# Reordering the work of five engines in a transformer sandwich kernel

### What is the reference?

```python
def _L0_attn_ref(x, w_gate, w_up, w_down):
    K_FACTOR = 0.5
    s = jax.nn.silu(jnp.einsum('bsh,ih->bsi', x, w_gate))
    B, S, I = s.shape
    k = int(K_FACTOR * I)
    _, idx = jax.lax.top_k(-jnp.abs(s), k)
    ...
    flat = flat.at[rows, idx.reshape(B * S, k)].set(0.0)
    s = flat.reshape(B, S, I)
    s = s * jnp.einsum('bsh,ih->bsi', x, w_up)
    return jnp.einsum('bsi,hi->bsh', s, w_down)
...
x = x + _layernorm(_L0_attn_ref(_layernorm(x), L0_attn_w_gate, L0_attn_w_up, L0_attn_w_down))
x = x + _layernorm(_L0_ffn_ref(_layernorm(x), L0_ffn_weight, L0_ffn_weight_scale))
```

### Which lines change?

The calls in the lists of TensorE, ScalarE, VectorE and GpSimd are put in another order; each is still made once, with its own waits. Three waits of TensorE in the lists are new (`mT_lo_ready`, where a gate product comes ahead of the down products of an earlier tile) and one is gone (`xT_lo_ready`, 4). One allocation parameter, `dynamic_dma_scratch_size`, goes from 4096 to 1024. In the diff, cut to its core and with the common indentation taken off, the parts are, in this order: VectorE's start, its loop and its end, TensorE's start, its loop and its end, and the parameter.

```diff
@@ -571,14 +571,14 @@
     silu(i)
     magnitude(i)
     mT_high(i - 2, 0)
+    mT_high(i - 2, 1)
     count(i, 0)
-    mT_high(i - 2, 1)
+    mT_high(i - 2, 2)
     count(i, 1)
-    mT_high(i - 2, 2)
     count(i, 2)
-    x2T_high(i - 3)
     xT_high(i + 1)
     count(i, 3)
+    x2T_high(i - 3)
     count(i, 4)
     count(i, 5)
     count(i, 6)
@@ -595,10 +595,10 @@
...
 xT_low(1)
+move_threshold(0, 1)
 x_hat(2)
-move_threshold(0, 1)
+up_low(3)
 move_threshold(0, 2)
 scale_lin(0)
 down_low(0)
 move_threshold(0, 3)
+stats_in(3)
+down_low(1)
+move_threshold(0, 4)
 make_product(0)
-move_threshold(0, 4)
-down_low(1)
-scale_lin(1)
-stats_in(3)
 move_threshold(0, 5)
-xT_low(2)
 largest_below(0)
 settle(0)
...
+hand_over(1)
+move_threshold(2, 1)
+keep(1)
+move_threshold(2, 2)
+make_product(2)
+move_threshold(2, 3)
+stats_in(4)
 down_stats(0)
-move_threshold(2, 0)
-make_product(2)
+move_threshold(2, 4)
 centre_down(0)
-move_threshold(2, 1)
-stats_in(4)
-hand_over(1)
-move_threshold(2, 2)
-keep(1)
 first_residual(0)
-middle_stats(0)
-move_threshold(2, 3)
-lin_low(0)
-x_hat(4)
 second_centre(0)
-move_threshold(2, 4)
-mT_low(1, 0)
-lin_low(1)
-mT_low(1, 1)
 move_threshold(2, 5)
 largest_below(2)
 settle(2)
 start_threshold(3)
+mT_low(1, 0)
+scale_lin(2)
+x2T_low(0)
+move_threshold(3, 0)
+mT_low(1, 1)
 make_product(3)
+move_threshold(3, 1)
+mT_low(1, 2)
+x_hat(4)
 scale_lin(3)
-move_threshold(3, 0)
-x2T_low(0)
...
-    settle(i - 1)
+    if i + 2 < TILES:
+        stats_in(i + 2)
     down_stats(i - 3)
     linear_stats(i - 4)
+    settle(i - 1)
+    start_threshold(i)
+    mT_low(i - 2, 0)
+    linear_norm(i - 4)
+    mT_low(i - 2, 1)
     if i + 2 < TILES:
-        stats_in(i + 2)
-    start_threshold(i)
+        x_hat(i + 2)
+    move_threshold(i, 0)
     centre_down(i - 3)
     first_residual(i - 3)
-    mT_low(i - 2, 0)
-    mT_low(i - 2, 1)
-    move_threshold(i, 0)
-    second_centre(i - 3)
-    if i + 2 < TILES:
-        x_hat(i + 2)
     make_product(i)
     move_threshold(i, 1)
-    linear_norm(i - 4)
     middle_stats(i - 3)
     mT_low(i - 2, 2)
-    x2T_low(i - 3)
+    second_centre(i - 3)
     move_threshold(i, 2)
-    hand_over(i - 1)
     xT_low(i + 1)
     move_threshold(i, 3)
+    x2T_low(i - 3)
+    hand_over(i - 1)
+    move_threshold(i, 4)
     keep(i - 1)
-    move_threshold(i, 4)
     move_threshold(i, 5)
     largest_below(i)
 
+down_stats(TILES - 4)
...
-mT_low(TILES - 3, 1)
 hand_over(TILES - 2)
 move_threshold(TILES - 1, 1)
+keep(TILES - 2)
+mT_low(TILES - 3, 1)
+move_threshold(TILES - 1, 2)
 make_product(TILES - 1)
-move_threshold(TILES - 1, 2)
-keep(TILES - 2)
 move_threshold(TILES - 1, 3)
 x2T_low(TILES - 4)
-middle_stats(TILES - 4)
+mT_low(TILES - 3, 2)
 move_threshold(TILES - 1, 4)
-mT_low(TILES - 3, 2)
 mT_low(TILES - 2, 0)
+mT_low(TILES - 2, 1)
+down_stats(TILES - 3)
 move_threshold(TILES - 1, 5)
 largest_below(TILES - 1)
-mT_low(TILES - 2, 1)
 settle(TILES - 1)
 mT_low(TILES - 2, 2)
+centre_down(TILES - 3)
 hand_over(TILES - 1)
+first_residual(TILES - 3)
 keep(TILES - 1)
-down_stats(TILES - 3)
-centre_down(TILES - 3)
-first_residual(TILES - 3)
 second_centre(TILES - 3)
+down_stats(TILES - 2)
 mT_low(TILES - 1, 0)
-down_stats(TILES - 2)
+centre_down(TILES - 2)
 mT_low(TILES - 1, 1)
+linear_stats(TILES - 4)
 mT_low(TILES - 1, 2)
-centre_down(TILES - 2)
-x2T_low(TILES - 3)
+middle_stats(TILES - 3)
 first_residual(TILES - 2)
 second_centre(TILES - 2)
-middle_stats(TILES - 3)
 middle_stats(TILES - 2)
+x2T_low(TILES - 3)
+linear_norm(TILES - 4)
 down_stats(TILES - 1)
 centre_down(TILES - 1)
+x2T_low(TILES - 2)
 first_residual(TILES - 1)
-linear_stats(TILES - 4)
-x2T_low(TILES - 2)
+linear_stats(TILES - 3)
 second_centre(TILES - 1)
-linear_norm(TILES - 4)
-linear_stats(TILES - 3)
+middle_stats(TILES - 1)
+linear_norm(TILES - 3)
 last_x2T_low(0)
+linear_stats(TILES - 2)
 last_x2T_low(1)
-linear_norm(TILES - 3)
-linear_stats(TILES - 2)
-middle_stats(TILES - 1)
 linear_norm(TILES - 2)
 linear_stats(TILES - 1)
 centre_last()
@@ -1223,134 +1223,137 @@
...
+gate(2, 3)
 up(2, 1)
-up(2, 2)
 pe.wait_ge(silu_ready, 3)
 mT(0, 0)
 mT(0, 1)
+mT(0, 2)
+up(2, 2)
 up(2, 3)
 xT(3)
-mT(0, 2)
 pe.wait_ge(xT_lo_ready, 4)
 down(0, 0)
+pe.wait_ge(flag_read, 1)
+flag(1)
+pe.wait_ge(mT_lo_ready, 3)
+gate(3, 0)
 down(0, 1)
 down(0, 2)
-gate(3, 0)
 gate(3, 1)
 gate(3, 2)
-pe.wait_ge(flag_read, 1)
-flag(1)
 gate(3, 3)
 pe.wait_ge(product_ready, 3)
 up(3, 0)
+up(3, 1)
 pe.wait_ge(silu_ready, 4)
 mT(1, 0)
-up(3, 1)
 mT(1, 1)
+mT(1, 2)
 pe.wait_ge(flag_read, 2)
 x2T(0)
 up(3, 2)
 up(3, 3)
-mT(1, 2)
...
@@ -1363,20 +1366,20 @@
     up(i, 0)
     pe.wait_ge(silu_ready, i + 1)
     mT(i - 2, 0)
+    mT(i - 2, 1)
+    mT(i - 2, 2)
     up(i, 1)
-    mT(i - 2, 1)
     up(i, 2)
     up(i, 3)
-    mT(i - 2, 2)
     pe.wait_ge(down_read, i - 2)
     down(i - 2, 0)
     pe.wait_ge(product_ready, i + 1)
-    flag(i - 1)
     xT(i + 1)
+    down(i - 2, 1)
     pe.wait_ge(lin_read, i - 3)
     x2T(i - 3)
-    down(i - 2, 1)
     down(i - 2, 2)
+    flag(i - 1)
     linear(i - 3)
 
 gate(TILES - 1, 0)
...
 x2T(TILES - 4)
-pe.wait_ge(down_read, TILES - 3)
-down(TILES - 3, 0)
+down(TILES - 3, 1)
 pe.wait_ge(product_ready, TILES)
 mT(TILES - 2, 0)
-down(TILES - 3, 1)
 mT(TILES - 2, 1)
 down(TILES - 3, 2)
+down(TILES - 2, 0)
 mT(TILES - 2, 2)
-down(TILES - 2, 0)
+down(TILES - 2, 1)
 pe.wait_ge(x2T_lo_ready, TILES - 3)
 flag(TILES - 1)
-down(TILES - 2, 1)
+linear(TILES - 4)
+down(TILES - 2, 2)
 mT(TILES - 1, 0)
-down(TILES - 2, 2)
+pe.wait_ge(flag_read, TILES)
+x2T(TILES - 3)
 mT(TILES - 1, 1)
 mT(TILES - 1, 2)
-pe.wait_ge(flag_read, TILES)
-x2T(TILES - 3)
 pe.wait_ge(down_read, TILES - 2)
 down(TILES - 1, 0)
 down(TILES - 1, 1)
 down(TILES - 1, 2)
 x2T(TILES - 2)
-linear(TILES - 4)
 linear(TILES - 3)
+linear(TILES - 2)
 last_x2T(0)
 pe.wait_ge(down_read, TILES)
 last_x2T(1)
-linear(TILES - 2)
 last_linear(0)
 last_linear(1)
 
@@ -1435,7 +1438,7 @@
...
+       dynamic_dma_scratch_size=1024)
     x = np.asarray(L0_attn_x)
 
     arrays = {
...
```

More of the change, by code:

```diff
@@ L351, in _ @@
             rstd(ln_in, 4)
+            rstd(ln_in, 5)
+            rstd(ln_mlp, 1)
             middle_eps(0)
-            rstd(ln_mlp, 1)
             rstd(ln_lin, 0)
-            rstd(ln_in, 5)
+            second_residual(0)
+            rstd(ln_in, 6)
+            rstd(ln_in, 7)
             middle_eps(1)
-            rstd(ln_in, 6)
-            second_residual(0)
             rstd(ln_mlp, 2)
+            rstd(ln_lin, 1)
+            rstd(ln_mlp, 3)
             middle_eps(2)
-            rstd(ln_lin, 1)
-            rstd(ln_in, 7)
             second_residual(1)
-            rstd(ln_mlp, 3)
             rstd(ln_lin, 2)
+            middle_eps(3)
             second_residual(2)
-            middle_eps(3)
             rstd(ln_in, 8)
@@ L372, in _ @@
                 rstd(ln_lin, i - 4)
+                second_residual(i - 4)
+                middle_eps(i - 3)
                 if i + 2 < TILES:
                     rstd(ln_in, i + 2)
-                second_residual(i - 4)
-                middle_eps(i - 3)
+            rstd(ln_mlp, TILES - 4)
             rstd(ln_lin, TILES - 5)
-            rstd(ln_mlp, TILES - 4)
             second_residual(TILES - 5)
@@ L384, in _ @@
             middle_eps(TILES - 3)
+            rstd(ln_lin, TILES - 4)
+            rstd(ln_mlp, TILES - 1)
+            second_residual(TILES - 4)
             middle_eps(TILES - 2)
-            rstd(ln_mlp, TILES - 1)
-            rstd(ln_lin, TILES - 4)
-            second_residual(TILES - 4)
             rstd(ln_lin, TILES - 3)
@@ L469, in _ @@
             count(0, 1)
+            up_high(3)
             count(0, 2)
@@ L472, in _ @@
             count(0, 3)
-            xT_high(2)
             down_high(1)
             count(0, 4)
+            down_high(2)
             count(0, 5)
-            down_high(2)
             down_high(3)
+            down_high(4)
             silu(1)
+            count(0, 6)
             magnitude(1)
-            count(0, 6)
-            down_high(4)
+            xT_high(2)
+            count(1, 0)
             down_high(5)
+            count(1, 1)
             down_high(6)
+            count(1, 2)
             down_high(7)
-            count(1, 0)
+            count(1, 3)
+            count(1, 4)
+            silu(2)
+            count(1, 5)
+            mT_high(0, 0)
+            magnitude(2)
+            mT_high(0, 1)
             down_high(8)
[L488 to L491, removed]
+            xT_high(3)
+            count(1, 6)
+            mT_high(0, 2)
             down_high(9)
[L493 to L498, removed]
+            count(2, 0)
             down_high(10)
-            count(1, 6)
-            magnitude(2)
-            count(2, 0)
             count(2, 1)
@@ L505, in _ @@
             count(2, 2)
-            lin_high(1)
[L507 to L513, removed]
-            lin_high(2)
[L515 to L519, removed]
+            count(2, 3)
+            count(2, 4)
```

(247 more changed lines are left out.)

33 lines of the change are left out of this document (16 added, 17 removed).

### What did one profiled run look like?

One profiled execution on the slowest core, in us unless ns is written; L12 is line 12 of the kernel. 1 busy time (PEld: TensorE's weight loads), 2 busy tenths in 40 slices (PEclk: granted clock), 3 DMA queues, 4 the chain that ended last, 5 costly groups with the idle time before them and its releaser, 6 DMA issues.

```text
span 464.3 us, 6732 instructions
## 1 busy us (share of the span) xinstructions
PE 445.7 (96%) x2220; PEld 375.3 (81%) x2220; DVE 351.0 (76%) x898; ACT 275.2 (59%) x378; POOL 66.3 (14%) x151
## 2 busy tenths in 40 slices
PE   6999989899999999999999999999999999998894
PEld 4878877788888888888888888888888888886783
DVE  5958888988795878567777777777777757778775
ACT  5879767777548283665546656564765656476110
POOL 1300001011211110111102011110111111020124
PEclk9999999999999999999999999999999999999999
DMA  8960000000202010020100202001010100111002
GB/s 338 406 236 1 1 23 2 0 25 0 71 0 68 2 48 22 1 70 0 43 27 2 68 2 68 2 23 47 1 70 0 47 0 23 25 46 47 1 0 92
DMA packets 10250, 22.58 MB, mean 49 GB/s; under 512 B 1153, under 2 KB 1153, under 8 KB 10209
## 3 DMA queue, kind: packets, MB, share of 16 engines
q1 hardware_dynamic: 10208, 22.10, 13.5%
HBM read 17.90 MB, written 4.19 MB: 48 GB/s over the span
## 4 chain that ended last, share of the span: by engine, by line
PE 79%; DVE 8%; DMA 3%; ACT 2%; SPq 2%; DVEq 2%; issue 2%; POOL 1%; POOLq 0%; ACTq 0%
PE ps_gate L1107 7%; PE ps_down L1107 7%; PE ps_gate L1108 7%; PE ps_gate L1110 7%; PE ps_down L1110 7%; PE ps_down L1108 7%; PE ps_up L1107 7%; PE ps_up L1108 7%; PE ps_up L1110 7%; DMA weights_low<-w_lin_t_dram 3%; PE ps_gate L1162 3%; PE ps_lin L1107 2%; PE ps_lin L1108 2%; PE ps_lin L1110 2%; SPq L285 2%; ACT signs L436 2%
## 5 line engine op out<-in xcount | busy, mean ns | idle before, releaser
L436 ACT ACTIVATE signs<-mag,thr 128x1383 int8<-128x1383 f32 x112 | 162.4, 1450 | 81.8 <-DVE thr L689 73.9
L1107 PE MATMUL ps_gate<-gate_hi,xT_hi 128*128 128x512 f32 x180 | 66.8, 371 | 2.8 <-DVE gate_lo L638 2.8
L1107 PE MATMUL ps_up<-up_hi,xT_hi 128*128 128x512 f32 x180 | 68.8, 382 | 0.0
L1107 PE MATMUL ps_down<-down_hi,mT_hi 128*128 128x512 f32 (+1 forms) x165 | 67.2, 407 | 1.4 <-DVE xT_lo L638 1.4
L1108 PE MATMUL ps_gate<-gate_lo,xT_hi 128*128 128x512 f32 x180 | 66.4, 370 | 0.0
L1108 PE MATMUL ps_up<-up_lo,xT_hi 128*128 128x512 f32 x180 | 66.4, 370 | 0.0
L1110 PE MATMUL ps_down<-down_hi,mT_lo 128*128 128x512 f32 (+1 forms) x165 | 64.6, 391 | 0.0
L1108 PE MATMUL ps_down<-down_lo,mT_hi 128*128 128x512 f32 (+1 forms) x165 | 64.4, 390 | 0.0
L424 ACT ACTIVATE gated<-ps_gate,ln_in_rstd 128x1376 f32<-128x1376 f32 x16 | 22.5, 1409 | 55.7 <-PE ps_gate L1110 55.7
L1110 PE MATMUL ps_up<-up_hi,xT_lo 128*128 128x512 f32 x180 | 46.9, 369 | 0.0
L1110 PE MATMUL ps_gate<-gate_hi,xT_lo 128*128 128x512 f32 x180 | 46.8, 368 | 0.0
(11 more groups left out here) (170 smaller groups left out, 783.3 us busy)
## 6 DMA issues: line engine op xcount, KB each, us to landing
x_in<-x_dram SPq DMA_DIRECT2D x16, 256.0 KB, 3.0
x_res<-x_dram SPq DMA_DIRECT2D x14, 256.0 KB, 2.6
out_dram<-x_res SPq DMA_DIRECT2D x14, 256.0 KB, 2.0
weights_low<-w_gate_t_dram SPq DMA_DIRECT2D x4, 688.0 KB, 5.9
weights_low<-w_up_t_dram SPq DMA_DIRECT2D x4, 688.0 KB, 10.8
weights_low<-w_down_t_dram SPq DMA_DIRECT2D x5, 512.0 KB, 14.0
weights_low<-w_lin_t_dram SPq DMA_DIRECT2D x1, 1024.0 KB, 14.3
mag<-x_dram SPq DMA_DIRECT2D x2, 256.0 KB, 2.7
```

The costliest lines, as they stand in the source:

```text
L436: nc.scalar.activation(signs[:, :], mag[:, n % 2, 0:INNER + PADS], ACT.Sign, bias=thr[:, :], scale=-1.0, accum_out=signed[:, :]).then_inc( ...
L1107: nc.tensor.matmul(dst, lhs_hi, rhs_hi, start=first, stop=False)
```

### How long did it take before?

| | |
|---|---|
| time, median of 3 runs | 467.4 us (465.32 to 468.44) |
| the profiled execution's own time | 466.08 us |
| span in its profile | 464.3 us |
| TensorE (PE) busy | 445.7 us, 96% |
| VectorE (DVE) busy | 351.0 us, 76% |
| ScalarE (ACT) busy | 275.2 us, 59% |
| GpSimd (POOL) busy | 66.3 us, 14% |
| mean granted TensorE clock | 0.998 of full speed |

### What did the forecast say?

TensorE was taken to bound most of the kernel, leaving its idle time at start and end to win: -1.3 - 1.9 = -3.2 us, so 467.4 - 3.2 = 464.2 us, between 459.5 and 468.5 us.

### Did it help?

| | before | after |
|---|---|---|
| median of 17 runs each | 467.37 us (465.32 to 468.61) | 465.2 us (464.1 to 467.75) |
| span of the profiled execution | 464.3 us | 462.6 us |

A forecast was written before the change was run, and what follows sets the result against it.

The forecast's parts named there:

- The end, forecast at -1.9 us: Last tiles and tail: -1.7 - 0.7 - 0.9 + 1.4 = -1.9 us, from filled waits and earlier statistics less lost cover.
- -2.4 us for the waits: At the end: linear(TILES - 4) and more of down(TILES - 2), moved ahead of the last masked tile, fill 1.7 + 0.7 us.
- -0.9 us for the last statistics: Behind the last matmul: statistics began behind a normalisation; with the linear layers earlier, that delay of 0.9 us should go.
- +1.4 us because tile 14's linear layer no longer covers the copies: At the end: linear(TILES - 2) no longer covers the copies between last_x2T and last_linear, costing about 1.4 us.
- the two waits that the prediction named for it: TensorE's waits of 1.7 and 0.7 us at the end, to be filled by linear(TILES - 4) and more of down(TILES - 2).
- The start, forecast at -1.3 us: First 100 us: three waits of 3.6 us go, the first product starts about 2.3 us later; sum -1.3 us.
- three waits of 3.6 us: TensorE in the start: waits of 1.4 + 1.2 + 1.0 us, all expected to go as their inputs come earlier or are asked for later.
- 2.3 us for a later first product: In the start: make_product(0) moves behind four calls and starts about 2.3 us later, with TensorE waiting before up(1, 0).
- The third, of the first down product (1.4 us): In the start: a TensorE wait of 1.4 us, one of the three expected to go.
- The loop, forecast as unchanged: Between 100 and 400 us TensorE is busy 50.00 us in every 50 us; new orders can only keep or spoil that.
- the feared stall of 1 us per tile: Loop: x2T(i - 3) has only nine matmuls ahead; 8 iterations stall about 1 us each, 472 us; slower by over 1%: 0.11.

### Why was the prediction right, and where it was wrong?

**The main cause.** The gain is the new order of the last tiles. With that part of the change alone the kernel took 465.48 us against 466.9 us (ratio 0.9967), as much as the whole change (0.9962); with the new start and loop alone it took 467.48 us (1.0014). The allocation parameter had its old value in both, so it did not make the gain. From the last tile's first gate product to the end it takes 62.9 us instead of 64.8 us in all four kernels that have the whole new end. Three shifts make up the 1.9 us: TensorE's waits before the last transposes fell from 2.6 us (1.65 for the flag, 0.71 and 0.28) to 0.7 us; one new wait of 1.1 us came ahead of the last linear layer; and the tail of VectorE and GpSimd work behind the last matmul fell from 6.8 to 5.6 us. The sum is -1.9 + 1.1 - 1.2 = -2.0 us, against -1.9 us measured; the 0.1 us between them is not assigned.

**The end, forecast at -1.9 us: right in its sum, in the sign of each term, and wrong in which call fills which wait.** The prediction had -2.4 us for the waits that tile 12's linear layer and more of tile 14's down product would fill, -0.9 us for the last statistics, which stood behind a normalisation, and +1.4 us because tile 14's linear layer no longer covers the copies of the last transposes. Measured: -1.9, -1.2 and +1.1 us. That the sum agrees to 0.1 us is in part luck, as misses of 0.5, 0.3 and 0.3 us cancel. The tail gave 0.3 us more than forecast, since GpSimd too was free earlier: its residual of tile 14 begins at 456.94 us instead of 458.63 us, so the last `rstd` waits less behind it.

Tile 12's linear layer fills neither of the two waits that the prediction named for it. The 0.7 us stood ahead of the transposes of tile 14's masked rows, more than 10 us before this layer. It went because that mask is ready 2.0 us earlier (counted from the last tile's first gate product), as it now stands ahead of the last `make_product` on VectorE, and because more of tile 13's down product stands ahead of those transposes. The 1.7 us stood ahead of tile 15's flag, in front of this layer in both orders, and shrank to 0.7 us as a group of twelve matmuls of tile 14's down product now stands ahead of the flag. What tile 12's layer covers is a wait that the new order would itself open: the last mask is ready 2.9 us later than before, counted from the last tile's first gate product. With this layer alone put back late, TensorE waited 2.15 us for the last mask and the end grew by 3.75 us, 1.3 us of them in matmuls at the lower clock.

**What the end's forecast had not seen.** It counted the move of tile 14's linear layer as a cost alone. With that move alone undone, the end was 1.4 us longer, not shorter: the wait of 1.1 us went, but TensorE waited 2.1 us for tile 15's centred rows. Those need two linear layers as cover, and one of the two had been spent elsewhere.

**The start, forecast at -1.3 us: the step that failed.** The prediction took three waits of 3.6 us as gone and added 2.3 us for a later first product. Two of the three went (2.2 us). The third, of the first down product (1.4 us), stayed at 1.6 us: it is for the low part of tile 3's transposes, and these now stand directly ahead of it, without the third part of `mT(0)` in between. Two entries were missing from the sum: a wait of 1.8 us for the third part of `up_low`, since `up_high(2)` now stands behind the first silu and magnitude on ScalarE and begins at 20.42 us instead of 16.02 us, and 1.0 us won at the first gate product, which starts at 8.83 us instead of 9.82 us. VectorE's first gated product (`make_product(0)`) came 1.8 us later, at 34.61 us, rather than the 2.3 us assumed, and TensorE's wait for it went from 1.0 to 2.4 us. All in all the start's waits went from 9.2 to 9.6 us, and the loop began 0.2 us earlier, which is within the scatter of kernels with the same start (180.20 and 180.43 us with the old one).

**The method that failed with it.** The sum treated the waits of the start as independent. With VectorE's first gated product alone put back to where it was, TensorE's wait for it fell by 1.7 us, and a wait of 2.4 us came at the next gate product. The kernel took 467.14 us (ratio 0.9998), no gain over the kernel after (465.2 us) but a loss; in its profile the loop began 2.5 us later, and 1.5 us of these lie in matmuls behind the new wait that ran at half the clock. With the scaling that holds VectorE until 31 us moved away, the next load, which landed at 32.4 us, held it instead, and the time stayed at 465.2 us. In these two trials, taking away a wait brought out the next thing that held the same engine, once VectorE's threshold chain and once the next load, and no time was won.

**The loop, forecast as unchanged: nearly.** No wait of TensorE came in it, so the feared stall of 1 us per tile behind the later x2T did not occur. It still takes 219.5 to 219.6 us instead of 219.1 us, in every kernel with the new loop, about 0.05 us per tile. The allocation parameter is not the cause: with the new loop it is 219.58 us at the old value and 219.47 to 219.57 us at the new one. No row shows what is.

**Total.** Forecast 464.2 us, measured 465.2 us. The forecast change was -3.2 us and the spans differ by -1.7 us: the start fell short by 1.1 us and the loop by 0.4 us, while the end gave what was forecast. The medians moved by 2.2 us.

### What carries over to other kernels?

Cut a pipelined kernel at marks that stand for the same work before and after, and compare the stretches: here three subtractions put the gain in the last 14% of the span, and each end stretch came out the same, 62.9 or 64.8 us, in other kernels with the same lists, while whole times scatter by 3 us. And when a wait shrinks, look in the order of calls at what now stands ahead of it, and not at what was moved nearby. Where an engine waits for a chain of small steps on others, do not add up its waits; ask which chain or load comes next when one is taken away. And count the work that can be put into waits as a stock: a layer used to cover one wait is missing at the next.

### What did the runs show of the hardware that was not expected?

In four of the eight profiles the granted clock of TensorE fell from full speed (2.4 GHz) to half (1.2 GHz) in the middle of the work, and each time the engine had just been idle: at the wait of 2.15 us for the last mask, and in the start at waits of 1.8, 2.1 and 2.4 us. It came back within a few microseconds, while TensorE was busy throughout. Here is the start of the kernel with only start and loop new (windows of TensorE, columns as above), in which it had waited 1.8 us for `up_lo`:

```profile
20.00:24.00 4.00, 2.18 (x10) 0.91 1.05 387
24.00:28.00 4.00, 4.00 (x15) 0.66 0.86 291
28.00:32.00 4.00, 4.00 (x22) 1.00 0.68 256
```

Fifteen matmuls are done where the kernel with `make_product(0)` back, at the full clock, does 21 in the same 4 us. The loop then begins 0.8 us later than in the kernel after. The same lists met the same wait of 1.8 us in the five other kernels with this start and the clock did not fall there, so it is not the wait's length alone that decides. The Trainium skill ("TensorE: Matmul & The Clock Gate", "What's actually happening") names these two levels for an idle and a busy engine; the trace agrees, with 0.50 and 1.00 as the only steady values.

All three falls in the start are in the six profiles with the new start, and none is in the two with the old one, whose waits in the first 60 us, apart from those for the first operands and the first weights, are at most 1.4 us. That does not show that the new start makes such falls more frequent, and the mean granted clock, which is known for every run, does not bear it out: it is 0.994 over the 35 runs of the kernel before and 0.994 over the 12 runs with the new start and loop. Lower clocks come with the old start too: 16 of those 35 runs of the kernel before had a mean of 0.993 or less, with spans of 465.2 to 466.7 us, and the other 19 had spans of 463.5 to 465.1 us. So a profile without a fall, like that of the kernel before (0.998), shows one execution and not the usual one. Where in those runs the clock was low is not known, as they were not profiled, and the mean also takes in the idle stretch behind the last matmul.
